# Sparse experts with the tokens stationary and the weights moving, all shared blocks in front, blank rows filled during the attention

## The chip, the cores and the metric

One Trainium2 chip, one core of it. The metric is the device time of one execution of the whole program in microseconds (us).

## What is computed

Two transformer layers on x of 4 x 512 tokens, 256 wide, in float32: each is x + attention, normalised, then + a feed-forward part, normalised. The first attention has 16 heads with a segment memory, the second is a linear attention, the second feed-forward part is a gated one of 704. The change is in the first feed-forward part, a mixture of experts (H = 341):

```python
shared = jax.nn.silu(x @ sw1.T) * (x @ sw3.T) @ sw2.T
probs = jax.nn.softmax(x @ wr.T, axis=-1)
top_p, top_i = jax.lax.top_k(probs, 2)          # of 8 experts
top_p = top_p / jnp.sum(top_p, axis=-1, keepdims=True)
# y = shared + sum over the two chosen experts of top_p * expert(x), each expert a gated part like the shared one
```

## The kernel before, in words

Phases follow each other with a barrier between: norm `n0`, first attention (`attn0_phase`), norm `n1`, experts (`moe_phase`), norm `n2`, second attention, norm, gated part, norm. Products are made from 16-bit halves: x and w are split into a high and a low half, and `three` issues high-high, high-low and low-high into the same float32 bank.

**The expert phase** works on blocks of 128 tokens. There are 16 shared blocks (`"s"`, tokens in their own order, the shared weights) and 39 expert blocks (`"e"`): every token is copied in DRAM to the region of each of its two experts (`x_by_expert`, 8 regions of 2176 rows of 1040 bytes), and a block is 128 rows of one region. 39 is the most that can be needed. `BLOCKS` orders them: 12 shared, 39 expert, 4 shared (`FIRST = 12`).

*Routing.* TensorE makes the logits, ScalarE the exponentials, VectorE (DVE) the two best experts, the place of each token (`places`) and the table of which expert and rows each block has (`table`). These steps hang on the blocks 0 to 5 (`ROUTE`), the rank matmuls on `RANK_AT`. GpSimd (POOL) then copies the rows with indirect DMAs: 16 for first choices (L795), 9 that blank the 128 rows behind each region's last token (L799), 16 for second choices (L804). The row's last words, its destination and its gate, are rewritten by DVE between (`meta`, L1020). SyncE (SP) waits for all of them and loads the blocks (L765).

*Weights.* 27 tiles of 128 x 768 are loaded by SP into a ring of six (L755); ScalarE makes the high half (L908), DVE the low half (L966), or POOL for the tiles in `POOL_TILES` (L785, L789). `LO_EACH` says how many low halves DVE makes behind each block; the first expert product waits for all.

*A block.* Input rows of an expert block are turned by TensorE (L832, four 16-bit turns into one of two banks) and copied out by DVE (L984). In `products` the weights are stationary: for each of three hidden tiles, two halves of the width and three splits, 128 x 128 weights are loaded and 128 columns of tokens move, for `w1` (bank `up`) and `w3` (bank `vp`), 36 matmuls. Hidden units are then on the partitions:

```python
for dst, col in ((up, 0), (vp, KC * P)):
    for h in range(HT):
        for kc in range(KC):
            last = three(dst[i % 2][:, h * P:(h + 1) * P], lambda p: wcol(p, h, col + kc * P, P), ...
```

ScalarE applies SiLU (L914), DVE multiplies (L973), ScalarE makes the high half (L921), DVE the low half (L977), and `down` makes nine matmuls of 256 columns with the hidden tokens stationary (L870). For an expert block the weights' address comes from a register (`weights`, L836). ScalarE scales the result by the gate (L931), POOL scatters it to `y_by_choice` (L808). TensorE's order is a loop: turn block i+3, products of block i+1, down product of block i. At the end SP loads the chosen rows by batch and choice (L774), each behind the addition that frees its buffer, and POOL and DVE add them (L815, L1093).

**The first attention** runs 16 rounds of about 49 us. In the first slots of a round SP loads an eighth of the next weights (`load_weights`, L1262) twice into one buffer: the second load waits until POOL has split the first (`weights`, L1284). After that SP stores the round's output (L1268).

## Time and profile before

| what | us |
|---|---|
| median of 3 runs (1784.05 to 1792.99) | 1787.11 |
| the profiled execution's own time | 1787.03 |
| its span | 1785.2 |
| TensorE busy (matmul) | 1303.1, 73% |
| DVE / ScalarE / POOL busy | 965.2 / 822.5 / 639.0 |
| mean granted clock | 0.85 |

The span in 40 slices (44.6 us each; digits are tenths busy, PEclk tenths of full speed):

```profile
PE   1599999999999999998226269999116666642993
DVE  4466565656566655555366322222456777774336
ACT  5665555656555555554154212223154555535331
POOL 1353444444444423333134711111323444443501
PEclk9899999999999999999658679999555666655997
DMA  2200000000000000000313511110310000000101
```

The first attention is the long run of nines up to about 870 us. The expert phase goes from 928.5 to 1277 us, about slices 21 to 29: a patchy start, a hole, five slices of dense work, a hole. Names with `f_` are the expert phase's, `a_` an attention's, `n_` a norm's. A line such as "L822" is that of the helper `three`, so groups are told apart by tiles: `f_up` and `f_vp` are products, `f_yp` the down product, `f_tx` the turned input.

### The profile page before, as it was taken

What the parts mean: (1) busy time and instruction counts of PE and PEld (TensorE: products, weight loads), DVE (VectorE), ACT (ScalarE), POOL (GpSimd) and SP (SyncE); (2) the same over time, 40 slices, a digit from 0 to 9 for tenths busy, and PEclk for the clock granted to TensorE, in tenths of its full rate; (3) what the DMA queues carried; (4) which work ended last, traced back from release to release, by engine and by line L of the source; (5) the groups of instructions that cost most, each with busy time, mean ns of one, the idle gap of its engine ahead of it and who ended that gap; (6) DMA issues with size and microseconds to landing.
All of it is one profiled execution on the core that took longest, in us unless ns stands there. A gap on an engine that the chain in (4) does not pass through costs nothing. (4 is left out here: it accounts for less than half of the span.)

```text
span 1785.2 us, 38568 instructions
## 1 busy us (share of the span) xinstructions
PE 1303.1 (73%) x14556; PEld 953.3 (53%) x14556; DVE 965.2 (54%) x2426; ACT 822.5 (46%) x1631; POOL 639.0 (36%) x554
## 2 busy tenths in 40 slices
PE   1599999999999999998226269999116666642993
PEld 1367667776677776676215257777113444431551
DVE  4466565656566655555366322222456777774336
ACT  5665555656555555554154212223154555535331
POOL 1353444444444423333134711111323444443501
PEclk9899999999999999999658679999555666655997
DMA  2200000000000000000313511110310000000101
GB/s 88 71 10 14 13 10 9 14 14 13 13 13 10 9 5 4 4 2 5 100 43 110 193 58 54 50 53 25 94 53 1 0 0 0 0 0 21 36 0 47
DMA packets 38049, 56.23 MB, mean 31 GB/s; under 512 B 7533, under 2 KB 30447, under 8 KB 37520
## 3 DMA queue, kind: packets, MB, share of 16 engines
q1 hardware_dynamic: 34064, 44.54, 8.2%
q0 software_dynamic: 3840, 9.66, 1.5%
q8 instruction: 102, 1.67, 0.4%
q14 instruction: 43, 0.35, 0.1%
HBM read 40.33 MB, written 14.76 MB: 31 GB/s over the span
## 5 line engine op out<-in xcount | busy, mean ns | idle before, releaser
L1330 PE MATMUL a_pj<-xt,a_w 128*128 128x512 f16 x768 | 190.6, 386 | 23.4 <-DMA a_beta<-betas 12.9
L1594 ACT ACTIVATE a_ms<-a_mem 128x516 f32<-128x516 f32 x112 | 67.4, 601 | 271.8 <-PE a_mem L1482 271.8
L1330 PEld LDWEIGHTS a_pj<-xt,a_w 128*128 128x128 f16 x768 | 65.8, 99 | 106.0 <-issue 27.6
L1709 DVE RECIPROCAL a_rdk<-a_numk 128x2 f32<-128x2 f32 x112 | 19.0, 170 | 190.7 <-PE a_numk L1467 190.1
L1300 POOL TENSOR_TENSOR a_sm<-a_sm,a_red 128x512 f32<-128x512 f32 x32 | 33.4, 1042 | 207.8 <-DVE a_red L1664 207.8
L973 DVE TENSOR_TENSOR f_hv<-f_vp,f_sil 128x384 f32<-128x384 f32 x55 | 30.6, 557 | 137.2 <-ACT f_sil L914 137.2
L1645 DVE SCALAR_TENSOR_TENSOR a_sg<-a_x,a_ee 128x512 f32<-128x512 f32 x128 | 100.1, 782 | 7.6 <-ACT a_ee L1560 7.2
L914 ACT ACTIVATE f_sil<-f_up 128x384 f32<-128x384 f32 x55 | 26.8, 488 | 161.6 <-PE f_vp L822 161.6
L808 POOL DMA_INDIRECT y_by_choice<-f_yb,f_xg x39 | 38.4, 984 | 175.2 <-ACT f_yb L931 175.2
L1295 POOL TENSOR_TENSOR a_vs<-a_v,a_vs 128x512 f16<-128x512 f32 x64 | 73.6, 1160 | 74.6 <-ACT a_v L1566 74.4
L2006 POOL TENSOR_TENSOR a_sds<-a_sd,a_sds 128x512 f16<-128x512 f32 x51 | 66.1, 1325 | 89.5 <-ACT a_sds L1978 89.5
L1367 PE MATMUL a_pj<-a_w,xt 128*64 128x256 f16 x1536 | 95.7, 274 | 0.9 <-ACT a_x L1558 0.9
L1315 POOL TENSOR_TENSOR a_at<-a_at,a_am 128x512 f32<-128x512 f32 x64 | 81.3, 1272 | 37.6 <-DVE a_at L1683 29.0
L304 PE MATMUL n_pt<-ident,n_hi 128*128 128x128 f16 x96 | 12.4, 310 | 112.0 <-ACT n_hi L248 112.0
L1330 PE MATMUL a_tr<-a_wo,a_att 128*128 128x256 f16 x768 | 90.3, 275 | 4.1 <-DVE a_att L1691 1.6
L1330 PEld LDWEIGHTS a_tr<-a_wo,a_att 128*128 128x128 f16 x768 | 74.5, 99 | 19.8 <-issue 7.0
L1691 DVE TENSOR_TENSOR a_att<-a_tr,a_att 128x256 f16<-128x256 f32 x128 | 48.4, 420 | 67.8 <-ACT a_att L1600 67.8
L285 POOL TENSOR_TENSOR x_sb<-x_sb,n_shift 128x1024 f32<-128x1024 f32 (+1 forms) x16 | 32.1, 2024 | 147.2 <-DVE n_shift L161 147.2
L1560 ACT ACTIVATE a_ee<-a_ee 128x512 f32<-128x512 f32 x128 | 83.7, 654 | 0.0
L1724 DVE SCALAR_TENSOR_TENSOR a_am<-a_numq,a_rdq,a_beta 128x128 f32<-128x128 f32 x256 | 78.0, 346 | 9.5 <-DVE a_rdq L1719 0.9
L1367 PEld LDWEIGHTS a_pj<-a_w,xt 128*64 128x64 f16 x1536 | 80.0, 110 | 6.0 <-ACT a_x L1558 1.4
L1467 PE MATMUL a_numq<-a_ms,a_sg 128*64 128x129 f32 x1024 | 81.5, 277 | 0.7 <-ACT a_ms L1594 0.7
(270 smaller groups left out, 3616.1 us busy)
## 6 DMA issues: line engine op xcount, KB each, us to landing
f_wst<-w_ffn SPq DMA_DIRECT2D x33, 384.0 KB, 4.7
f_xg<-x_by_expert SPq DMA_DIRECT2D x39, 130.0 KB, 2.1
a_wst<-w_attn SPq DMA_DIRECT2D x24, 192.0 KB, 2.4
f_zb<-y_by_choice SPq DMA_DIRECT2D x8, 512.0 KB, 4.3
x_first<-x_turned SPq DMA_DIRECT2D x4, 512.0 KB, 5.7
a_at<-wo_attn SPq DMA_DIRECT2D x1, 2048.0 KB, 12.3
y_attn<-a_yst SPq DMA_DIRECT2D x128, 16.0 KB, 1.5
y<-y_attn SPq DMA_DIRECT2D x4, 512.0 KB, 6.8
```

The source lines that it names most:

```text
L808: pool.indirect_dma_start(z_dram, bass.IndirectOffsetOnAxis(xg[:, e % NX, D:D + 1], 0), yb[:, e % 3], None, bounds_check=2 * TOK - 1, oob_ ...
L1295: pool.tensor_tensor(vs[:, 1, 2 * i:2 * i + 2], v32[:, new.par, 2 * i:2 * i + 2], vs[:, 0, 2 * i:2 * i + 2], ALU.subtract).then_inc(m["vlo ...
L1315: pool.tensor_tensor(at[:, u.par, 2 * t:2 * t + 2], at[:, u.par, 2 * t:2 * t + 2], am[:, t], ALU.add).then_inc(m["at_r"], 1)
L1330: last = pe.matmul(out, wa(i), xa(j), start=start and n == 0, stop=stop and n == 2, skip_group_check=True)
L1367: last = pe.matmul(pj[i % 2][HALF[c], s * 256:(s + 1) * 256], xt[:, p, kc, t0:t0 + SEG], wcol(q, new.k, 2 * KQV + kc * HG * DH + c * 256, ...
L1467: last = pe.matmul(out[HALF[c], h, 0:DH + 1], sg[:, u.par, kind, h, j, c, :], ms[:, c, h, 0:DH + 1] if j else ms0[:, 0:DH + 1], start=h == ...
L1560: act.activation(ee[:, c, :], ee[:, c, :], ACT.Exp, scale=-1.0).then_inc(m["ex_r"], 1)
L1594: act.activation(ms[:, :, :, 0:DH + 1], mem[:, :, :, 0:DH + 1], ACT.Copy).then_inc(m["ms_r"], 1)
L1645: v.scalar_tensor_tensor(sg[:, new.par, kind, h, :, c, :], x32[:, ci, :].rearrange("p (j s) -> p j s", s=SEG), 0.0, ee[:, c, :].rearrange( ...
L1691: last = v.tensor_tensor(att_rows(1, 2 * t + s), att_cols(ATT_BANK[t], s), att_rows(0, 2 * t + s), ALU.subtract)
L1724: last = v.scalar_tensor_tensor(am[:, j // 2, j % 2, h * DH:(h + 1) * DH], numq[:, h, 0:DH], rdq[:, h:h + 1], beta[:, u.k * PAIRS + h, :], ...
L2006: pool.tensor_tensor(sds[:, 1, i, :], sd[:, i, :], sds[:, 0, i, :], ALU.subtract).then_inc(m["sdlo"], 1)
```

## The change

- `products`: tokens stationary (128 x 128), weights moving in slices of 341 columns, 12 matmuls a block. Weights are packed anew: 2132 columns per expert, in three pieces of 682, 682 and 768 (`PIECES`); the `w3` slice begins at an odd column. Tokens are now on the partitions of `up` and `vp`.
- `flip`: a new step on TensorE turns the product `hv` (float32, three turns of 128 x 128 with a float32 identity) into the single bank `ht`; high and low halves are made from there. The order becomes: turn i+3, products i+2, flip i+1, down i. The turned input has one bank instead of two.
- `FIRST = 16`: all shared blocks come before the expert blocks.
- `POOL_TILES` has four tiles instead of five; `LO_EACH` starts at block 4; `ROUTE` counts by `hidden(i + 2)`; `RANK_AT` is 1.
- The nine blanking scatters go. Instead SP copies a blank region from DRAM to DRAM in the first attention, eight whole regions and one of 128 rows, one in each of rounds 0 to 8, between its two weight loads (`FILLS`).
- The second choices' last words are written by POOL, eight tiles at a time (`gates` holds the scaled gates).
- The eight loads of chosen rows go at once, into `xrow` and the weights' ring (`chosen`), each with a semaphore of its own.

```diff
-FIRST = 12
...
+FIRST = TILES
+PIECES = ((0, 2 * HID0), (2 * HID0, 2 * HID0), (4 * HID0, HT * D))
+FAR = 1 << 20
+FILLS = [(r * REGION, REGION) for r in range(E0)] + [(E0 * REGION, P)]
...
-    POOL_TILES = (2, 5, 8, 11, 14)
+    POOL_TILES = (2, 3, 4, 6)
...
-        w = ph.sb("w", [P, E0 + 1, 2, HT, WC], F16)
-        sil = ph.sb("sil", [P, 2, HT * P])
+        w = ph.sb("w", [P, E0 + 1, 2, WT], F16)
+        sil = ph.sb("sil", [P, 2, HID0])
...
+
+        def chosen(r, b):
+            if r:
+                return wst[:].rearrange("p q c -> p (q c)")[:, b * TPB * D:(b + 1) * TPB * D].rearrange(
+                    "p (t d) -> p t d", d=D)
+            return xrow[:, b * TPB:(b + 1) * TPB, 0:D].bitcast(F32)
...
-                    sp.dma_start(wst[:, q % NW], w_dram[e * HT + q % HT]).then_inc(w_in[q % NW], 16)
+                    at0, n = PIECES[q % HT]
+                    sp.dma_start(wst[:, q % NW, 0:n], w_dram[e, :, at0:at0 + n]).then_inc(w_in[q % NW], 16)
...
-                sp.wait_ge(m["scat0"], 16 * TILES)
-                sp.wait_ge(m["scatz"], 16 * (E0 + 1))
-                sp.wait_ge(m["scat1"], 16 * TILES)
+                for i in range(4):
+                    sp.wait_ge(m[f"scat{i}"], 8 * TILES)
...
+                sp.wait_ge(m["w_lov"], NQ - len(POOL_TILES))
+                sp.wait_ge(m["w_lop"], len(POOL_TILES))
                 for b in range(B):
                     for r in range(2):
-                        if b:
-                            sp.wait_ge(m[f"z_add{r}"], b)
-                        sp.dma_start(zb[:, r], src[:, r, b]).then_inc(m[f"z_in{r}"], 16)
+                        sp.dma_start(chosen(r, b), src[:, r, b]).then_inc(z_in[r][b], 16)
...
+                pool.wait_ge(blank_in, 16 * len(FILLS))
...
-                                            None).then_inc(m["scat0"], 16)
-                pool.wait_ge(m["r_zero"], 1)
-                for e in range(E0 + 1):
-                    pool.indirect_dma_start(xs_dram, bass.IndirectOffsetOnAxis(zidx[:, e:e + 1], 0), zsrc[:],
-                                            None).then_inc(m["scatz"], 16)
+                                            None).then_inc(m[f"scat{t // 8}"], 16)
                 pool.wait_ge(m["r_idx1"], 1)
-                pool.wait_ge(m["r_meta1"], 1)
-                for t in range(TILES):
-                    pool.indirect_dma_start(xs_dram, bass.IndirectOffsetOnAxis(idx[:, 1, t:t + 1], 0), xrow[:, t],
-                                            None).then_inc(m["scat1"], 16)
+                for half in range(2):
+                    some = slice(half * 8, half * 8 + 8)
+                    pool.wait_ge(m[f"scat{half}"], 8 * TILES)
+                    pool.tensor_copy(xrow[:, some, D:D + 1], ztab[:, 1, some].unsqueeze(2)).then_inc(m["r_meta1"], 1)
+                    pool.tensor_copy(xrow[:, some, D + 1:D + 2].bitcast(F32),
+                                     gates[:, 1, some].unsqueeze(2)).then_inc(m["r_meta1"], 1)
+                    pool.wait_ge(m["r_meta1"], half * 2 + 2)
+                    for t in range(half * 8, half * 8 + 8):
+                        pool.indirect_dma_start(xs_dram, bass.IndirectOffsetOnAxis(idx[:, 1, t:t + 1], 0), xrow[:, t],
+                                                None).then_inc(m[f"scat{2 + half}"], 16)
...
-                    if e >= 2:
-                        pe.wait_ge(m["xb_r"], e - 1)
+                    if e:
+                        pe.wait_ge(m["xb_r"], e)
                     for q in range(2 * KC):
-                        last = pe.transpose(tx[e % 2][:].bitcast(F16)[:, q * P:(q + 1) * P], xg[:, e % NX, q * P // 2:(q + 1) * P // 2].bitcast(F16),
-                                            ident[:])
+                        last = pe.transpose(tx[:, q * P:(q + 1) * P],
+                                            xg[:, e % NX, q * P // 2:(q + 1) * P // 2].bitcast(F16), ident[:])
...
-                    for dst, col in ((up, 0), (vp, KC * P)):
-                        for h in range(HT):
-                            for kc in range(KC):
-                                last = three(dst[i % 2][:, h * P:(h + 1) * P], lambda p: wcol(p, h, col + kc * P, P),
-                                             lambda p: xt[:, p, kc, e * P:(e + 1) * P] if kind == "s" else
-                                             xb[:, e % 3, p * KC + kc],
-                                             h == 0 and kc == 0, h == HT - 1 and kc == KC - 1)
+                    for dst, col in ((up, 0), (vp, HID0)):
+                        for kc in range(KC):
+                            for n, (p, q) in enumerate(((0, 0), (1, 0), (0, 1))):
+                                last = pe.matmul(dst[i % 2][:, 0:HID0],
+                                                 xt[:, p, kc, e * P:(e + 1) * P] if kind == "s" else
+                                                 xb[:, e % 3, p * KC + kc],
+                                                 wcol(q, kc * 2 * HID0 + col, HID0), start=kc == 0 and n == 0,
+                                                 stop=kc == KC - 1 and n == 2, skip_group_check=True)
                     last.then_inc(m["uv_full"], 1)
 
+                def flip(i):
+                    pe.wait_ge(m["h_ready"], i + 1)
+                    if i:
+                        pe.wait_ge(m["hl_r"], i)
+                    for h in range(HT):
+                        last = pe.transpose(ht[:, h * P:(h + 1) * P], hv[:, i % 2, h * P:(h + 1) * P], ident32[:])
+                    last.then_inc(m["t_full"], 1)
+
                 def down(i, wcol):
-                    pe.wait_ge(m["hh_r"], i + 1)
                     pe.wait_ge(m["hl_r"], i + 1)
                     if i >= 2:
                         pe.wait_ge(m["y_out"], i - 1)
                     for h in range(HT):
                         last = three(yp[i % 2][:, 0:D], lambda p: (hh, hl)[p][:, i % 2, h * P:(h + 1) * P],
-                                     lambda p: wcol(p, h, 2 * KC * P, D), h == 0, h == HT - 1)
+                                     lambda p: wcol(p, 4 * HID0 + h * D, D), h == 0, h == HT - 1)
                     last.then_inc(m["y_full"], 1)
...
                     if 0 <= i + 3 < NB and BLOCKS[i + 3][0] == "e":
...
+                    if 0 <= i + 2 < NB:
+                        if i + 2 == FIRST:
+                            pe.wait_ge(m["r_blocks"], 1)
+                        held[i + 2] = weights(i + 2)
+                        products(i + 2, held[i + 2])
                     if 0 <= i + 1 < NB:
-                        if i + 1 == FIRST:
-                            pe.wait_ge(m["r_blocks"], 1)
-                        held[i + 1] = weights(i + 1)
-                        products(i + 1, held[i + 1])
+                        flip(i + 1)
                     if 0 <= i:
                         down(i, held.pop(i))
...
-                    act.wait_ge(m["h_ready"], i + 1)
+                    act.wait_ge(m["t_full"], i + 1)
...
                         act.wait_ge(m["y_full"], i - 1)
-                    act.activation(hh[:, i % 2], hv[:, i % 2], ACT.Copy).then_inc(m["hh_r"], 1)
+                    act.activation(hh[:, i % 2], ht[:, 0:HT * P], ACT.Copy).then_inc(m["hh_r"], 1)
...
-                for i in range(-1, NB):
-                    ahead = lo_tiles(2 + sum(LO_EACH[:i + 1])) + NW
-                    if i + 1 < NB:
-                        silu(i + 1)
+                for i in range(-2, NB):
+                    ahead = lo_tiles(2 + sum(LO_EACH[:max(i + 2, 0)])) + NW
+                    if i + 2 < NB:
+                        silu(i + 2)
+                    if 0 <= i + 1 < NB:
                         hidden_hi(i + 1)
                     if i >= 0:
                         output(i)
...
-                    v.tensor_tensor(hl[:, i % 2], hv[:, i % 2], hh[:, i % 2], ALU.subtract).then_inc(m["hl_r"], 1)
+                    v.tensor_tensor(hl[:, i % 2], ht[:, 0:HT * P], hh[:, i % 2], ALU.subtract).then_inc(m["hl_r"], 1)
...
+                    own(v.scalar_tensor_tensor(gates[:].rearrange("p r t -> p t r"), top[:, :, 0:2], SCALE,
+                                               bcast(mx[:].unsqueeze(2), P, TILES, 2), ALU.mult, ALU.mult))
+                    v.tensor_copy(xrow[:, :, D:D + 1], ztab[:, 0].unsqueeze(2))
+                    own(v.tensor_copy(xrow[:, :, D + 1:D + 2].bitcast(F32), gates[:, 0].unsqueeze(2)))
...
                         block_in(i + 3)
+                    if 0 <= i + 2 < NB:
+                        hidden(i + 2)
                     if 0 <= i + 1 < NB:
-                        hidden(i + 1)
                         hidden_lo(i + 1)
-                        if i + 1 in ROUTE:
-                            ROUTE[i + 1]()
-                        for _ in range(LO_EACH[i + 1] if i + 1 < len(LO_EACH) else 0):
-                            weight_lo(todo.pop(0))
+                    if i + 2 in ROUTE:
+                        ROUTE[i + 2]()
+                    for _ in range(LO_EACH[i + 2] if 0 <= i + 2 < len(LO_EACH) else 0):
+                        weight_lo(todo.pop(0))
...
-RANK_AT = 2
-META_AT = 8
-LO_EACH = (1, 1, 1, 1, 1, 2, 3, 4, 2, 2, 1, 1)
+RANK_AT = 1
+LO_EACH = (0, 0, 0, 0, 1, 2, 2, 2, 2, 2, 2, 2, 2, 2, 2)
...
                 def load_weights(new, half):
 
+                    if half and new.n < len(FILLS):
+                        to, blank, filled = fill
+                        a, rows = FILLS[new.n]
+                        sp.dma_start(to[a:a + rows, :].rearrange("(p n) w -> p (n w)", p=P),
+                                     blank[:, 0:rows // P * ROW]).then_inc(filled, 16)
```

## Rows read from the trace of the kernel before

**Rows 1.** View by windows (busy us and instructions, PEclk, DMA share, GB/s)

```profile
990.00:1000.00 10.00, 5.76 (x67) 5.12 (x66) 5.71 (x8) 6.55 (x12) 7.95 (x7) 0.84 0.97 337
...
1150.00:1200.00 50.00, 46.72 (x497) 36.28 (x496) 14.52 (x30) 13.78 (x30) 10.16 (x11) 1.00 0.18 53
```

**Rows 2.** Timeline, routing and scatters (start us, us, engine, line, out<-in, idle before)

```profile
968.48 0.17 DVE L1033 CAST f_idx<-f_at 128x16 uint32<-128x16 f32 x1
...
976.31 2.00 POOL L789 TENSOR_TENSOR f_w<-f_wst,f_w 128x768 f16<-128x768 f32 x1
...
978.48 1.15 POOL L795 DMA_INDIRECT x_by_expert<-xrow,f_idx  x1 [0.17 <-issue]
...
1001.35 0.96 POOL L799 DMA_INDIRECT x_by_expert<-f_zsrc,f_zidx  x1 [0.30 <-issue]
...
1033.07 0.96 POOL L804 DMA_INDIRECT x_by_expert<-xrow,f_idx  x1 [0.30 <-issue]
...
1038.77 0.61 PE L832 MATMUL f_tx<-ident,f_xg 128*128 128x128 f16 x4 [37.64 <-DMA f_xg<-x_by_expert]
```

**Rows 3.** Timeline, the start of the first expert block

```profile
1048.37 0.95 DVE L966 SCALAR_TENSOR_TENSOR f_w<-f_wst,f_w 128x768 f16<-128x768 f32 x1
...
1049.53 2.13 PE L822 MATMUL f_up<-f_xb,f_w 128*128 128x128 f16 x18 [2.14 <-issue]
```

**Rows 4.** Timeline, the end of the expert stage, and the same loads elsewhere

```profile
1237.25 1.62 PE L822 MATMUL f_up<-f_xb,f_w 128*128 128x128 f16 x18 [0.34 <-DVE f_hv L973]
...
1245.36 0.46 ACT L931 ACTIVATE f_yb<-f_yp,f_xg 128x256 f32<-128x256 f32 x1
...
1249.97 21.03 SPq L774 DMA_DIRECT2D f_zb<-y_by_choice  x8
...
1275.73 1.23 DVE L1093 TENSOR_TENSOR y<-y,f_zb 128x1024 f32<-128x1024 f32 x1 [5.12 <-POOL y L815]
...
872.75 0.38 SPq L134 DMA_DIRECT2D y<-y_attn  x1
...
885.67 4.02 DVE L149 BATCH_NORM_STATS2 n_stats<-y 128x6 f32<-128x256 f32 x12 [6.42 <-DMA y<-y_attn]
```

**Rows 5.** Timeline of TensorE, shared and expert blocks

```profile
1043.79 0.39 PE L832 MATMUL f_tx<-ident,f_xg 128*128 128x128 f16 x4
...
1044.01 1.17 PE L822 MATMUL f_up<-xt,f_w 128*128 128x128 f16 x18
...
1222.05 0.39 PE L832 MATMUL f_tx<-ident,f_xg 128*128 128x128 f16 x4
...
1222.70 1.69 PE L822 MATMUL f_up<-f_xb,f_w 128*128 128x128 f16 x18 [0.26 <-issue]
...
1225.96 0.41 PE L822 MATMUL f_yp<-f_w,f_hh 128*128 x2
...
1244.59 1.17 PE L822 MATMUL f_up<-xt,f_w 128*128 128x128 f16 x18
...
1246.60 0.38 PE L822 MATMUL f_yp<-f_w,f_hh 128*128 128x256 f16 x2
...
1247.59 1.17 PE L822 MATMUL f_up<-xt,f_w 128*128 128x128 f16 x18
```

**Rows 6.** Timeline, matmuls of 512 columns and weight loads of 32-bit turns, first attention

```profile
69.56 2.76 PE L1330 MATMUL a_pj<-xt,a_w 128*128 128x512 f16 x12
...
823.64 0.42 PEld L1403 LDWEIGHTS a_tr<-a_ident,a_sg 128*128 128x128 f32 x4 [0.58 <-DVE a_at L1683]
```

**Rows 7.** Timeline of SP and POOL in the first attention, and one DMA issue

```profile
71.16 1.04 POOL L1300 TENSOR_TENSOR a_sm<-a_sm,a_red 128x512 f32<-128x512 f32 x1 [6.08 <-DVE a_red L1664]
...
168.61 21.52 SPq L1262 DMA_DIRECT2D a_wst<-w_attn  x2
...
192.26 0.83 POOL L1284 TENSOR_TENSOR a_wst<-a_wst,a_wsc 128x384 f32<-128x384 f32 x1 [2.52 <-DMA a_wst<-w_attn]
...
a_at<-wo_attn SPq DMA_DIRECT2D x1, 2048.0 KB, 12.3
```

More of the change, by code:

```diff
@@ L657, with moe_phase @@
 HT = -(-HID0 // P)
-FIRST = 12
-def moe_phase(nc, name, w_dram, xt, xrow, y, ident, wr_dram, upper_dram, ztab_dram, tab_dram, xs_dram, z_dram):
-    WC = 2 * KC * P + D
+FIRST = TILES
+PIECES = ((0, 2 * HID0), (2 * HID0, 2 * HID0), (4 * HID0, HT * D))
+FAR = 1 << 20
+FILLS = [(r * REGION, REGION) for r in range(E0)] + [(E0 * REGION, P)]
+def moe_phase(nc, name, w_dram, xt, xrow, y, ident, wr_dram, upper_dram, ztab_dram, tab_dram, xs_dram, z_dram, eye_dram,
+              blank_in):
+    WC = HT * D
+    WT = sum(n for _, n in PIECES)
     NW, NX = 6, 8
@@ L720, in moe_phase @@
         yp = [ph.ps(f"yp{i}", [P, 512]) for i in range(2)]
-        tx = [ph.ps(f"tx{i}", [P, 512]) for i in range(2)]
-        rp = tx[0]
+        ht = ph.ps("ht", [P, 512])
+        rp = ph.ps("tx", [P, 512])
+        tx = rp[:].bitcast(F16)
         m = {n: ph.sem(n) for n in (
-            "const_in w_hi w_lov w_lop w_sc c_set wr_hi wr_lo r_logits r_sub r_exp r_own r_hot r_rank r_idx0 r_idx1 r_zero"
-            " r_blocks r_meta1 scat0 scat1 scatz uv_full sil_r h_ready hh_r hl_r y_full y_out tx_full xb_r z_add0"
-            " z_add1 z_in0 z_in1").split()}
+            "const_in w_hi w_lov w_lop w_sc c_set wr_hi wr_lo r_logits r_sub r_exp r_own r_hot r_rank r_idx0 r_idx1"
+            " r_blocks r_meta1 scat0 scat1 scat2 scat3 uv_full sil_r t_full h_ready hh_r hl_r y_full y_out tx_full xb_r z_add0"
+            " z_add1").split()}
         w_in = [ph.sem(f"w_in{i}") for i in range(NW)]
         x_in = [ph.sem(f"x_in{i}") for i in range(NX)]
+        z_in = [[ph.sem(f"z_in{r}_{b}") for b in range(B)] for r in range(2)]
         z_done = [ph.sem(f"z_done{i}") for i in range(3)]
-        eid, ebase, thr, jrow, jstart, zbase, tri = (slice(a, b) for a, b in TAB)
+        eid, ebase, thr, jrow, jstart, tri = (slice(a, b) for a, b in TAB)
         def lo_count(q):
             return sum(1 for i in range(q + 1) if i not in POOL_TILES)
+        def chosen(r, b):
[3 more added lines that the diff above has]
+            return xrow[:, b * TPB:(b + 1) * TPB, 0:D].bitcast(F32)
         def lo_tiles(count):
@@ L1111, in _moe_tables, with _pack_experts @@
     rows = np.broadcast_to(rows[None], (P, rows.size))
-    zbase = np.arange(E0 + 1)[None] * REGION + p[:, None]
+    blank = np.zeros((P, REGION // P, ROW), np.uint32)
+    blank[:, :, D] = FAR
     tri = np.broadcast_to((e[None] <= e[:, None]).reshape(1, -1), (P, E0 * E0))
-    return {"moe_tab": np.concatenate([rows, zbase, tri], axis=1).astype(np.float32),
-            "upper": (p[:, None] < p[None]).astype(np.float16),
+    return {"moe_tab": np.concatenate([rows, tri], axis=1).astype(np.float32),
+            "blank": blank.reshape(P, -1), "upper": (p[:, None] < p[None]).astype(np.float16),
             "ztab": (np.arange(2 * TILES)[None] * P + p[:, None]).astype(np.uint32)}
+def _pack_experts(w1, w3, w2):
+    import numpy as np
+    n, hid, _ = w1.shape
+    up = np.stack([w1, w3], axis=1).reshape(n, 2, hid, KC, P).transpose(0, 4, 3, 1, 2).reshape(n, P, -1)
+    rows = np.zeros((n, HT * P, D), np.float32)
+    rows[:, :hid] = w2.transpose(0, 2, 1)
+    return np.concatenate([up, rows.reshape(n, HT, P, D).transpose(0, 2, 1, 3).reshape(n, P, -1)], axis=2)
 BESIDE = (
@@ L1153, in unit, with attn0_phase @@
     return Unit(n) if 0 <= n < UNITS else None
-def attn0_phase(nc, w_dram, wo_dram, betas, mask_dram, xt, y_dram, ident, eye_dram):
+def attn0_phase(nc, w_dram, wo_dram, betas, mask_dram, xt, y_dram, ident, eye_dram, fill):
     KQV = 2 * HG * DH
```

97 lines of the change are left out of this document (40 added, 57 removed).

## The prediction

> **What bounds the kernel now.** I read the 40 slices first (front.md shows them): TensorE is busy and at full clock through the first attention, and the expert stage from 928 to 1277 us falls into four parts. Shares of the whole span say nothing here; each part has its own limit.
>
> Front. TensorE works on ten of the twelve leading shared blocks while weights arrive; at 990 to 1000 us the DMA engines are 0.97 busy at 337 GB/s, with TensorE 5.8 of 10 us [rows 1]. Then it stands still for 37.64 us, until the first gathered block is there, at 1038.77 [rows 2]. What ends last there is POOL's queue: 41 scatters, the first at 978.48, the last at 1033.07 [rows 2]. The places were known at 968.48; POOL was still making low halves of weights. The first expert product waits once more, for the last low half on DVE, which starts at 1048.37, and begins at 1049.53 [rows 3].
>
> Loop. 38 periods from 1049.53 [rows 3] to 1237.25 [rows 4] are 187.7 us, 4.94 each. TensorE is busy 46.7 of 50 us, DVE 14.5, ACT 13.8, POOL 10.2 of 50, clock 1.00 [rows 1]: TensorE is the bound, nothing else is near. Within a period, turns start at 1222.05 and products at 1222.70: 0.65 us, of which 0.26 is "issue" [rows 5]. A shared block with the same 45 matmuls takes 1247.59 - 1244.59 = 3.00 [rows 5]. So an expert block pays 1.94 more: 0.65 for the turns and their gap, and 1.25 because its 36 short matmuls, each with a weight load at an address in a register, take 1225.96 - 1222.70 = 3.26, 91 ns each, where the shared block's take 1246.60 - 1244.59 = 2.01, 56 ns each [rows 5].
>
> Tail. Last expert output 1245.36, loads of the chosen rows from 1249.97, last addition 1275.73 + 1.23 = 1276.96 [rows 4]. The loads go pair by pair, each behind the additions of the one before. The four trailing shared blocks lie beside this.
>
> **The change, term by term** (positive is saved).
>
> 1. *Scatters.* Nine of 41 go (the blank rows). POOL has only four weight tiles, early ones, so it is free when the places are ready. I take the places at 968.5 as now: three low halves fewer stand ahead of them on DVE, but ACT makes eight tiles ahead of its second SiLU instead of six and two of them wait for POOL, which I call even; ends 4 us either way. Price of a scatter: the first 16, beside weight loads, took 1001.35 - 978.48 = 22.87, or 1.43 each; the other 25 took 31.72, or 1.27 [rows 2]. Weight loads now run beside most of the 32: 1.40. The four small copies on POOL, shown by no row, get 1.5 in all (the first group of eight has long landed when its wait comes; 0.5 to 4). Last scatter at 968.7 + 31 x 1.40 + 1.5 = 1013.6; from last scatter to first turn is 5.7 now (1038.77 - 1033.07 [rows 2]), so the turn is at 1019.3, 19.5 earlier. Is the other work done by then? Ten blocks' products were done when the stall of 37.64 began; five more at 3.0 to 3.1 are 15.5, and the stall leaves 37.64 - 19.5 = 18.1. It just fits; at today's pace in the front it would not (rival B).
>
> 2. *From first turn to first expert product.* Now 10.76 us (1049.53 - 1038.77 [rows 2, 3]), with two shared blocks and the wait for a low half in it. After: one shared block at the lower clock (twelve matmuls of 341 columns, 3.5), then turning and down product of the one before (2.6), turns 1.2: 7.3. Saved 3.5; with term 1 the first expert product is at 1026.6, 23.0 earlier. The four blocks that leave the tail cost nothing here: they fill the stall. Without that cover they would cost 12 us.
>
> 3. *Loop.* 36 matmuls of 128 columns become 12 of 341. Price: 256 columns take (1247.59 - 1246.60)/9 = 0.110 [rows 5]; 512 take (2.76 - 0.17)/12 = 0.216, where 0.17 is the last one's tail (four turns read 0.39 but the next work starts after 0.22) [rows 5, 6]. In between, 341 is 0.144, so 1.73 for twelve. Three 32-bit turns: four loads stand in 0.42, 0.105 each [rows 6], 0.32 and a change-over, 0.37. Down product as now, 0.99. Input turns 0.22 [rows 5]. Sum 3.31; with today's whole gap of 0.43 it is 3.74. The gap comes from a sequencer that is never ahead while pairs are short; now each pair lasts 144 ns against the 91 that it needs, so it gets ahead, but the load of the expert number stays. I take 3.50. Waits: turning block i+1 needs the low half of block i, made one round earlier, and the single bank for input turns is copied (0.42) a round before it is needed; both have more than 1 us. DVE, ACT and POOL need about 1.5, 1.5 and 1.3 per block: covered. Saved 38 x (4.94 - 3.50) = 54.7, giving 133.0.
>
> 4. *Drain.* From last product to last output now 8.11 (1245.36 - 1237.25 [rows 4]); after: 1.7 products, then SiLU, multiply, turning, two halves and down product in a row with their hand-overs, 5.9. Saved 2.2. Last output at 1026.6 + 133.0 + 5.9 = 1165.5.
>
> 5. *Tail.* Output to first load stays 4.61 [rows 4]. Eight loads of 512 KB now go at once; the same eight at the start of the norm went from 872.75 and the last was used at 885.67: 12.9 [rows 4]. POOL's last addition starts when the seventh load is in, so the end is about 15.4 after the first issue; now it is 26.99. Saved 11.6. Additions read other buffers in the same shape: nothing.
>
> 6. *Fills.* Nine copies in DRAM, eight of 2.26 MB (2176 rows of 1040 bytes), go into SP's queue in the first attention, each right behind the first weight load of a round. The next load on that queue is issued 21.2 us later (the pair spans 21.52 [rows 7]), and POOL then waits 2.52 for it [rows 7]. A 2 MB load landed 12.3 us after issue, other loads ahead of it [rows 7], so a fill should be done in 7 to 14. Where it starts behind the start-up loads, POOL's second tile may be some us late against 6.08 of idle before its next work [rows 7]. Cost 1, bounds 0 and 24 (3 in each of eight rounds). It also competes with code loading; that is in the bound.
>
> Sum: 23.0 + 54.7 + 2.2 + 11.6 - 1 = 90.5. The profiled execution took 1787.03 (span 1785.2), the median is 1787.11, so the two agree: 1787.0 - 90.5 = **1696.5 us**.
>
> **A rule against row prices.** The fills: the Trainium skill, "DMA: Bandwidth & Descriptors", under HWDGE ordering, says an engine takes a ring's descriptors in ring order, so the next weight load cannot pass a fill. By that rule a fill slower than its window delays POOL in every round, rival C; the trace shows the window, not the fill.
>
> **Rivals.**
>
> A. *The new matmul form is dearer.* Half the moving slices start at an odd column of 16-bit data and all carry a register address. No row has either in this pair. If the six odd ones take twice 0.144, the period is 4.36: 38 x 0.86 = 33 us less, 1729. For it: register addresses cost 35 ns a pair now. Against: the down product already moves weights by register and takes 4.94 - 0.65 - 3.26 = 1.03, against 0.99 in a shared block [rows 5].
>
> B. *The front is held by its blocks and weight tiles, not by the scatters.* Weights and scatters share DMA engines that were 0.97 busy, and TensorE was 0.576 busy [rows 1], a pace of 3.1/0.576 = 5.4 us a block. Five more blocks are then 27 us, 9 more than the stall leaves, and the last tiles some 3 more: 12 us, 1709. For it: two tiles a block are still to be split. Against: nine fewer scatters in the same queues, and the long routing steps now lie ahead of the low halves.
>
> C. *Fills outlast their window.* At 80 GB/s a fill takes 28 us, POOL waits some 7 more in eight rounds, TensorE perhaps 5 of them: 40 us, 1737. Against: 337 GB/s was reached [rows 1].
>
> D. *Slower: the loop runs at 1.2 GHz.* Place: the expert loop. Turns rise from 4 to 7 a block and TensorE waits on other engines twice more. At the lower level a period is 12 x 0.284 = 3.41 (341 columns at 1.2 GHz) + 0.63 + 1.98 + 0.44 + 0.43 = 6.9, the turns and the down product at twice the prices of term 3: 38 x 1.95 = 74 lost, 37 saved elsewhere less 1: about +38, 1825. It decides from a period of 5.9. Against: at 46.7 busy of 50 the clock was 1.00 [rows 1], and by term 3 the share stays above 0.9. The Trainium skill, "TensorE: Matmul & The Clock Gate", Part 4, says transposes do not count as busy in the same way; that points to D, but turns would be 0.6 of 3.5 us.
>
> E. *Little changes*, because a wait I have not seen sets the loop at its old period and eats the rest: about 1785.
>
> **How the numbers follow.** Forecast 0.74, A 0.08, B 0.07, C 0.06, D 0.03, E 0.02. Low end: period 3.31 (-7), scatters at 1.27 and places 4 early (-8): 1681. High end: period 3.74 (+9), places 4 late, scatters 1.6 (+10), some fill cost (+10), with A or B alone also inside: 1730. Left outside: most of C, D, E. Half a per cent, about what a measurement can tell from no change, is 9 us. Faster 0.95, same 0.02, slower 0.03.
>
> **What the next profile should show.** First turn near 1019 and the stall before it about 10 us; 32 scatters without a break, places near 968; expert blocks every 3.5 us at clock 1.00; after the last output eight loads in one run and an end about 20 us later; in the first attention a DMA slice busy once a round, and POOL's wait for its second tile still 2.5 us, TensorE's share unchanged. Wrong would be: "issue" or a gap of over 0.1 us between products (A), DVE waiting for weights beyond 1019 (B), POOL waiting over 4 us for a weight tile in each round (C), PEclk near 0.5 in the loop (D).

## The result, and the profile after

The kernel after takes 1681.14 us in the median of four runs (1679.93 to 1682.78), the kernel before 1786.92 beside it; the ratio is 0.9404, 95% interval 0.9379 to 0.943. The gain is 106 us; 90.5 were forecast. In a later set of runs (e0) the same kernel took 1680.26 against 1784.90 (five runs, ratio 0.9416, 0.94 to 0.9432). The profiled execution took 1682.78, its span is 1681.0.

The slices of the page (PE busy, PEclk, DMA, in tenths):

```profile
PE   1599999999999999999851488994136676633992
...
PEclk9899999999999999999985698997556656655996
...
DMA  2510122120000000000011372223010000001001
```

The fills show in slices 2 to 9, where DMA reads 51012212 and read 20000000 before, and PE stays at 9 above them. The expert stage ends at slice 28.

The windows that answer to [rows 1] (busy us and instructions of PE, PEld, DVE, ACT, POOL; PEclk, DMA share, GB/s), with the tail as a third:

```profile
990.00:1000.00 10.00, 6.93 (x44) 4.99 (x42) 5.29 (x9) 6.42 (x13) 7.84 (x9) 0.83 0.83 273
1050.00:1100.00 50.00, 50.00 (x429) 40.14 (x428) 21.19 (x46) 20.29 (x47) 15.13 (x16) 1.00 0.26 77
1160.00:1170.00 10.00, 0.00 (x0) 0.00 (x0) 2.45 (x2) 0.00 (x0) 6.23 (x3) 0.50 1.04 341
```

TensorE is now busy 50.00 of 50 us in the loop, where it was 46.72. In the tail the DMA engines are busy all the time (1.04, 341 GB/s).

The front, answering to [rows 2, 3] (start us, us, engine, line, out<-in, idle before):

```profile
956.40 0.44 ACT L937 ACTIVATE f_sil<-f_up 128x341 f32<-128x341 f32 x1
...
966.00 0.17 DVE L1053 CAST f_idx<-f_at 128x16 uint32<-128x16 f32 x1
...
967.13 1.16 POOL L805 DMA_INDIRECT x_by_expert<-xrow,f_idx  x1 [11.68 <-DVE f_idx L1053]
...
1010.23 1.61 POOL L816 DMA_INDIRECT x_by_expert<-xrow,f_idx  x1 [0.30 <-issue]
...
1011.81 1.72 DVE L990 SCALAR_TENSOR_TENSOR f_w<-f_wst,f_w 128x682 f16<-128x682 f32 x2
...
1016.47 0.61 PE L844 MATMUL f_tx<-ident,f_xg 128*128 128x128 f16 x4 [4.84 <-DMA f_xg<-x_by_expert]
...
1021.92 1.03 PE L870 MATMUL f_up<-f_w,f_xb 128*128 x6
```

POOL is idle for 11.68 us ahead of its first scatter: the places now hold it, not its weight tiles. 32 scatters reach from 967.13 to 1010.23, 1.39 a scatter with the four copies in it. The stall ahead of the first turn is 4.84 (37.64 before), and the last two low halves on DVE (x2) end at 1013.5, three us before the turn.

One period of the loop, answering to [rows 5]:

```profile
1097.19 0.39 PE L844 MATMUL f_tx<-ident,f_xg 128*128 128x128 f16 x4
1097.41 1.03 PE L870 MATMUL f_up<-f_w,f_xb 128*128 x6
1098.28 1.04 PE L870 MATMUL f_vp<-f_w,f_xb 128*128 x6
1099.15 0.49 PE L882 MATMUL f_ht<-f_ident,f_hv 128*128 128x128 f32 x3
1099.48 0.38 PE L834 MATMUL f_yp<-f_w,f_hh 128*128 x2
...
1100.47 0.39 PE L844 MATMUL f_tx<-ident,f_xg 128*128 128x128 f16 x4
```

From turn to turn 3.28 us: 0.22 for the input turns, 0.87 and 0.87 for the two sets of six products, 0.33 for the hidden block's turns, 0.99 for the down product. No row carries an idle time. The products of w3, which start at an odd column, take the same 0.87 as those of w1.

The end of the stage, answering to [rows 4]:

```profile
1146.42 1.03 PE L870 MATMUL f_up<-f_w,f_xb 128*128 x6
...
1152.97 0.47 ACT L954 ACTIVATE f_yb<-f_yp,f_xg 128x256 f32<-128x256 f32 x1 [0.97 <-PE f_yp L834]
...
1156.43 0.38 SPq L785 DMA_DIRECT2D xrow<-y_by_choice  x1
...
1158.50 1.36 SPq L785 DMA_DIRECT2D xrow<-y_by_choice  x1
...
1161.28 2.95 SPq L785 DMA_DIRECT2D xrow<-y_by_choice  x1
1164.27 1.32 SPq L785 DMA_DIRECT2D f_wst<-y_by_choice  x1
...
1168.44 5.24 POOL L827 TENSOR_TENSOR y<-y,xrow 128x1024 f32<-128x1024 f32 x2 [0.60 <-DMA xrow<-y_by_choice]
1171.47 4.43 DVE L1104 TENSOR_TENSOR y<-y,f_wst 128x1024 f32<-128x1024 f32 x2 [2.30 <-POOL y L827]
```

The eight loads go at once, and the last addition ends at 1171.47 + 4.43 = 1175.90, 19.5 us after the first load; before it was 27.0.

### The profile page after: what moved, and what is told of

It reads as the page before. It is cut to its first block and busy times, and to the rows that moved or that the text cites. A ratio compares the mean times of both kernels' runs of the same rounds, so it can differ in the third digit from the quotient of the medians.

```text
span 1681.0 us, 35686 instructions
## 1 busy us (share of the span) xinstructions
PE 1251.9 (74%) x13401; PEld 902.9 (54%) x13401; DVE 955.9 (57%) x2422; ACT 816.2 (49%) x1631; POOL 625.8 (37%) x546
## 3 DMA queue, kind: packets, MB, share of 16 engines
q1 hardware_dynamic: 34992, 62.05, 11.7%
## 5 line engine op out<-in xcount | busy, mean ns | idle before, releaser
L1356 PE MATMUL a_pj<-xt,a_w 128*128 128x512 f16 x768 | 192.5, 388 | 21.7 <-DMA a_beta<-betas 12.3
L997 DVE TENSOR_TENSOR f_hv<-f_vp,f_sil 128x341 f32<-128x341 f32 x55 | 28.3, 514 | 102.6 <-ACT f_sil L937 100.5
L1508 PE MATMUL a_mem<-a_dd,a_skr 64*128 64x129 f32 x896 | 80.3, 297 | 1.5 <-DVE a_dd L1738 1.5
L1581 ACT ACTIVATE a_ee<-a_pj 128x512 f32<-128x512 f32 x128 | 77.4, 605 | 5.6 <-issue 3.4
## 6 DMA issues: line engine op xcount, KB each, us to landing
a_at<-wo_attn SPq DMA_DIRECT2D x1, 2048.0 KB, 11.6
```

The source lines that it names most:

```text
L1356: last = pe.matmul(out, wa(i), xa(j), start=start and n == 0, stop=stop and n == 2, skip_group_check=True)
L1508: last = pe.matmul(mem[:, c, h, 0:DH + 1], skr[HALF[c], u.par, h, j, :], dd[HALF[c], h, 0:DH + 1], start=False, stop=False, skip_group_che ...
L1581: act.activation(ee[:, c, :], pj[c][:], ACT.Relu, scale=-1 / WSCALE).then_inc(m["rl_r"], 1)
```

## The experiments

Four questions: what made the old loop slow (e1 to e4, e12), what the order, the scatters, the tail and the fills are worth (e5 to e8), how far one profile differs from another (e0), and whether there is a better version (e9 to e11). Profile times below start at the span's start.

### What made the loop slow: the addresses in registers

**e1: the kernel before, experts fixed in the code.** The same edit makes e2 of the kernel after. Such a kernel leaves out the choice of the expert: block e takes expert e modulo 8, and its output is not the layer's. That holds for e1, e2, e4 and e12. A "pair" is one weight load and its matmul.

```diff
-ev = pe.value_load(eidx[0:1, e:e + 1], min_val=0, max_val=E0)
-return lambda p, h, col, n: w[:, ds(ev, 1), p, h, col:col + n]...
+return lambda p, h, col, n: w[:, e % E0, p, h, col:col + n]
```

> The kernel before with the expert of each block fixed in the code (block number modulo 8), so no register is loaded and no weight address comes from one; the gathered blocks are multiplied by the wrong experts' weights. Theory S (the sequencer's work on register addresses made the loop slow): pairs fall from 91 to the shared block's 56 ns and the gap after the input turns goes, so an expert block costs a shared block's 3.00 plus turns of 0.22: period 3.22 instead of 4.94, 38 x 1.72 = 65 us, about 1722. Rival F (the form: 36 short matmuls with a weight load each are slow whenever they sit in an expert block): period stays near 4.94 and the time near 1787. Half way (only the number's load goes): 4.5, about 1770.

1719.61 us, ratio 0.9629 (0.9607 to 0.9651). Timeline of TensorE, one expert block:

```profile
1102.02 0.39 PE L832 MATMUL f_tx<-ident,f_xg 128*128 128x128 f16 x4
1102.24 1.17 PE L822 MATMUL f_up<-f_xb,f_w 128*128 128x128 f16 x18
1103.25 1.17 PE L822 MATMUL f_vp<-f_xb,f_w 128*128 128x128 f16 x18
...
1105.23 0.39 PE L832 MATMUL f_tx<-ident,f_xg 128*128 128x128 f16 x4
```

The 36 short matmuls take 56 ns each instead of 91, the turns are followed by products after 0.22 instead of 0.65, and the period is 3.21. Theory S holds, rival F falls: the old form with constant addresses is as quick as the new form.

**e2: the kernel after, experts fixed.**

> The kernel after with the expert of each block fixed in the code in the same way. Theory S: with 144 ns a pair the sequencer is ahead all the time, nothing to gain: period 3.28, time within 2 us of the kernel after (1681). Rival R (register addresses still cost something on each pair, hidden in the 0.145 us): period 3.1 to 3.2, 1673 to 1678.

1681.25 us (0.9418, 0.9401 to 0.9435), period 3.28 (turns at 1102.06 and 1105.34). Nothing gained: with pairs of 341 columns the register costs nothing.

**e3: the kernel after, each product cut in three; e4: the same with experts fixed.**

```diff
-for dst, col in ((up, 0), (vp, HID0)):
-    for kc in range(KC):
+for dst, col in ((up, 0), (vp, HID0)):
+    for c0, cn in ((0, 114), (114, 114), (228, HID0 - 228)):
+        for kc in range(KC):
```

> The kernel after, but each product of 341 columns of an expert block is cut in three (114, 114, 113 columns), each with its own weight load; addresses from the register; shared blocks as they were. The same columns, three times the pairs. Theory S: 36 pairs at 91 ns are 3.28 instead of 1.74, and the sequencer is late again after the input turns (0.43): period 5.2, 38 x 1.97 = 75 us slower, about 1756. Rival C (columns and weight loads in the array set the time, not the sequencer): 36 x 0.056 = 2.0, period 3.55, about 1691.

> The thirds of the run before, with the expert of each block fixed in the code. Theory S: 36 pairs at 56 ns are 2.0: period 3.55, 38 x 0.27 = 10 us above the kernel after, about 1691, and 65 us under the same thirds with register addresses. Rival F (short pairs are slow in expert blocks whatever the address): period 5.2, about 1756.

e3 took 1749.81 us (0.9796, 0.978 to 0.9812), e4 1686.27 (0.9431, 0.9415 to 0.9447). TensorE in e3:

```profile
1103.01 0.39 PE L844 MATMUL f_tx<-ident,f_xg 128*128 128x128 f16 x4
1103.66 1.61 PE L872 MATMUL f_up<-f_w,f_xb 128*128 x18 [0.26 <-issue]
1105.17 1.66 PE L872 MATMUL f_vp<-f_w,f_xb 128*128 x18
1106.73 0.52 PE L886 MATMUL f_ht<-f_ident,f_hv 128*128 128x128 f32 x3
...
1108.08 0.39 PE L844 MATMUL f_tx<-ident,f_xg 128*128 128x128 f16 x4
```

Nothing but the cut is new, and the old loop is back: 85 ns a pair ((1106.73 - 1103.66)/36), the same 0.65 from turns to products with the same 0.26 of "issue", period 5.07. In e4:

```profile
1103.20 1.07 PE L871 MATMUL f_up<-f_w,f_xb 128*128 128x114 f16 x18
1104.10 1.08 PE L871 MATMUL f_vp<-f_w,f_xb 128*128 128x114 f16 x18
1105.02 0.50 PE L885 MATMUL f_ht<-f_ident,f_hv 128*128 128x128 f32 x3
```

51 ns a pair and a period of 3.37. Both runs came out 5 to 6 us under what was expected, since 91 and 56 ns were prices of 128 columns. Pairs in ns:

| columns | address in the code | in a register |
|---|---|---|
| 114 | 51 (e4) | 85 (e3) |
| 128 | 56 (e1) | 91 (before) |
| 341 | 145 (e2) | 145 (after) |

**e12: the kernel before, the load of the expert number kept, addresses fixed.** e1 had taken away two things, the load and the addresses.

```diff
 ev = pe.value_load(eidx[0:1, e:e + 1], min_val=0, max_val=E0)
-return lambda p, h, col, n: w[:, ds(ev, 1), p, h, col:col + n]...
+return lambda p, h, col, n: w[:, e % E0, p, h, col:col + n]
```

> The kernel before with the expert number still loaded into a register for every block, but every weight address fixed in the code (block number modulo 8), so only the addresses are gone and the load is kept. Theory S1 (the addresses cost the 35 ns a pair, and the gap after the input turns comes from the sequencer having no lead when it reaches the load): pairs at 56 ns; the load is hidden behind the queue's lead or leaves up to 0.4 of gap: period 3.22 to 3.6. Within it: 3.22 if the load costs nothing by itself, 3.6 if the load makes the gap by itself; in the kernel after, with the load kept, there is no gap, so I expect 3.22 and 1720. Rival (the load costs the whole difference): 4.9, 1785.

1716.31 us (0.9605, 0.9589 to 0.9621):

```profile
1103.86 0.39 PE L832 MATMUL f_tx<-ident,f_xg 128*128 128x128 f16 x4
1104.09 1.17 PE L822 MATMUL f_up<-f_xb,f_w 128*128 128x128 f16 x18
```

0.23 from turns to products, the next turns at 1107.08, period 3.22. The load costs nothing by itself, and without the addresses both the 35 ns a pair and the gap are gone. That the gap comes from a sequencer (the part of an engine that reads its instructions) with no lead left when the load comes is an inference; it fits e3, where the gap is back, and the kernel after, where load and addresses stay and no gap shows.

The traces also say what an address costs. The pages count 38568 instructions before, 37281 in e1 and 37398 in e12. Per expert block that is 33 and 30 fewer: three belong to the load and 30 to the addresses, and the trace has these 30 as register instructions in TensorE's own queue (the views leave them out), one for each new weight address. 24 of them stand among the 36 pairs of the products, because one pair in three takes the address of the pair before. In the loop of the kernel before, a weight load with such an instruction ahead of it starts 124 ns after the load before it (819 cases), one without starts 15 ns after. 24 x 124 + 12 x 15 is 3.16 of the 3.26 us. The products of the kernel after have 8 new addresses in 12 pairs, by the same prices 1.05 us (an estimate) below 1.74 us of matmuls. So the 35 ns are a mean: what costs is each new address, and it shows where the matmuls behind it are shorter. No run changed the number of addresses at the same pairs, so this stays a reading of the traces.

### What the other parts are worth

**e5: twelve shared blocks in front, four behind.**

```diff
-FIRST = TILES
+FIRST = 12
-LO_EACH = (0, 0, 0, 0, 1, 2, 2, 2, 2, 2, 2, 2, 2, 2, 2)
+LO_EACH = (0, 0, 0, 0, 2, 3, 3, 3, 4, 3, 3)
```

> The kernel after with only twelve shared blocks in front and four behind the expert blocks, as before (low halves spread over eleven rounds instead of fifteen). Theory P (in front the shared blocks fill a wait that is there anyway): first expert product about when it is now, 1021.9, since scatters set it; four blocks of 3.06 come behind the expert blocks, but the loads and additions of the chosen rows lie beside them, so what is added is 4 x 3.06 less what of drain and tail they cover (the chosen rows need 23 us after the last expert output): last expert output moves out by 0 to 3, end 0 to 4 us later: 1681 to 1685. Rival Q (the four blocks cost their full length): 12 us later, 1693. Rival Q2 (fewer blocks in front bring the first expert block forward by a few us): 1676 to 1680.

1685.29 us (0.9432, 0.9404 to 0.9461), 4 above the kernel after; two of its four runs (1679.76 and 1681.43) are no slower than that kernel. The first turn:

```profile
1021.59 0.61 PE L844 MATMUL f_tx<-ident,f_xg 128*128 128x128 f16 x4 [21.90 <-DMA f_xg<-x_by_expert]
```

The stall is 21.90 instead of 4.84 (7.99 in e0): the four blocks had filled it, and what they filled was paid already. First product to last output is 133.9 instead of 131.1 us, since the products of two shared blocks now lie between the last expert block's and its down product. Theory P holds: nothing near the 12 us of rival Q. The intervals overlap, so the times alone do not show the 4 us; the trace shows 2.8 of them here.

**e6: no fills; POOL scatters the blank rows between the two sets, as before.**

> The kernel after without the nine fills; the blank rows are scattered by POOL in nine indirect transfers between the two sets, as before. Theory: nine scatters at 1.39 are 12.5 us on the path to the first expert block; the first attention gets its 1.5 us back: stall ahead of the first turn 17 instead of 4.84, 1692. Rival (the front is held by its blocks and low halves, the last of which ends at 1013.5, so the first turn at 1016.5 has only 3 us of scatters ahead of it): the same 12.5 us come in full here too, since delay is added and not taken; the two differ only if the fills cost much more than 1.5: then 1681 or less.

1691.66 us (0.9491, 0.946 to 0.9522):

```profile
964.91 1.16 POOL L813 DMA_INDIRECT x_by_expert<-xrow,f_idx  x1 [10.63 <-DVE f_idx L1065]
...
1026.28 0.61 PE L856 MATMUL f_tx<-ident,f_xg 128*128 128x128 f16 x4 [18.89 <-DMA f_xg<-x_by_expert]
```

First scatter to first turn 61.4 us, 49.3 in the kernel after: 12.0 for nine scatters, 1.34 each, all of it on the path. Against e0's 50.8 it is 10.6; the times differ by 10.5.

**e7: the loads of the chosen rows chained again.**

```diff
 for r in range(2):
+    if b:
+        sp.wait_ge(m[f"z_add{r}"], b)
     sp.dma_start(chosen(r, b), src[:, r, b]).then_inc(z_in[r][b], 16)
```

> The kernel after with the loads of the chosen rows chained as before: each pair of loads waits for the additions of the pair before (buffers of their own stay). Theory: from the first load to the end of the last addition it takes the 27.0 us of the kernel before instead of 19.5: 7.5 slower, 1689. Rival (the loads queue behind one another anyway, nothing is won by issuing them at once): within 2 us, 1681 to 1683. My forecast's own term was 11.6: 1693.

1689.33 us (0.9463, 0.9445 to 0.948). SP's queue:

```profile
1156.99 0.38 SPq L787 DMA_DIRECT2D xrow<-y_by_choice  x1
1157.42 0.50 SPq L787 DMA_DIRECT2D f_wst<-y_by_choice  x1
1163.95 0.36 SPq L787 DMA_DIRECT2D xrow<-y_by_choice  x1
```

From first load to the end of the additions 1184.2 - 1157.0 = 27.2, as before the change. Unchaining is worth 27.2 - 19.5 = 7.7 us (8.5 against e0's 18.7), not the 11.6 of my term.

**e8: each fill three times, two of them into a tensor that nobody reads.**

> The kernel after with each fill issued three times, the second and third into a scratch tensor that nobody reads: 6.6 MB a round. A fill landed in 9.8 us (median), the next weight load on the queue is issued some 21 us after. Theory W (a fill costs nothing while it fits its window): three need about 28 us, so the weight load behind them lands some 7 to 12 us late in eight rounds; POOL waits 2.5 for it now and has 6 us of idle before its next work, so 1 to 6 us reach TensorE a round: 8 to 50 us slower, POOL's wait for a weight tile 8 to 14 in these rounds. Rival V (loads pass the fills: the queue's engines take them side by side): POOL's wait stays near 2.5 and the time within 3 us, 1681 to 1684.

1687.58 us (0.9469, 0.9443 to 0.9496), 6 above the kernel after. POOL in the first attention:

```profile
74.78 0.83 POOL L1313 TENSOR_TENSOR a_wst<-a_wst,a_wsc 128x384 f32<-128x384 f32 x1 [15.84 <-DMA a_wst<-w_attn]
106.60 0.83 POOL L1313 TENSOR_TENSOR a_wst<-a_wst,a_wsc 128x384 f32<-128x384 f32 x1 [2.55 <-DMA a_wst<-w_attn]
151.97 0.83 POOL L1313 TENSOR_TENSOR a_wst<-a_wst,a_wsc 128x384 f32<-128x384 f32 x1 [3.73 <-DMA a_wst<-w_attn]
202.49 0.83 POOL L1313 TENSOR_TENSOR a_wst<-a_wst,a_wsc 128x384 f32<-128x384 f32 x1 [4.55 <-DMA a_wst<-w_attn]
```

Rival V falls. The weight load issued at 58.96, 15 us behind the three fills of the first round, came 15.8 us later instead of 2.5: it did not pass them. The Trainium skill ("DMA: Bandwidth & Descriptors", HWDGE ordering) says that each DMA engine takes the descriptors of a ring in ring order, and the trace agrees. In the next two rounds the weight load is issued 26 and 38 us behind the fills, and POOL waits 2.55 and 3.73 (3.75 at that place before the change). In the five rounds from 177 to 373 us it is issued 20.5 to 21.4 us behind them, and POOL waits 3.79 to 5.70, where the kernel after has 2.5 to 2.6: three fills, 6.8 MB, outlast those windows too, by 1 to 3 us. In the kernel after a fill lands in 9.8 us (median of eight; the first, beside the start-up loads, 16.2), and POOL waits 2.47 and 2.50 us for the two weight tiles behind the first two. Theory W has the right mechanism and, with 8 to 50 us for 8 to 14 us of waiting a round, too high a price.

### How far profiles differ, and a better version

**e0: the kernel after again; e9: ACT's weight tiles limited; e10: and DVE makes both additions of the last quarter; e11: and the fills one round later.**

```diff
 # e9
-while q < min(ahead, NQ):
+while q < min(ahead, {-2: 5, -1: 8}.get(i, NQ), NQ):
 # e10, POOL
-for b in range(B):
+for b in range(B - 1):
 # e11
-if half and new.n < len(FILLS):
+if half and 1 <= new.n <= len(FILLS):
...
-a, rows = FILLS[new.n]
+a, rows = FILLS[new.n - 1]
```

> The kernel after, unchanged, on the same chip as the three that follow, to compare them with and to see how far the end of the first attention moves from one profile to another: 1681 plus or minus 1; the end of the first attention between 865.5 and 870.5, since six profiles with the fills range over 865.79 to 871.81.

> The kernel after with ACT's high halves limited at the start of the expert stage: five before its second hidden block and eight before its third, not eleven at once; now the second SiLU waits from 946.15 to 956.40 behind nine weight tiles. Theory L (the places hang on that wait): first scatter 32.6 us after the stage's start instead of 36.84, the whole chain of scatters 4 earlier, and the stall ahead of the first turn hardly changes because TensorE's work moves forward too: 1677. Rival M (DVE has 31 us of routing work and the stage's low halves to do, and TensorE has 16 blocks to do by then): nothing, 1681.

> The limit of the run before, and DVE makes both additions of the last quarter of the chosen rows instead of leaving one to POOL. DVE needs 1.23 for one, POOL 2.6, and DVE's last addition waits for POOL's last: the end of the additions 2.5 us earlier, from 19.5 to 17.0 after the first load; with theory L 1674.5. If the last load sets the end (rival), at most 1 is won.

> The two edits of the run before, and the nine fills begin one round later (rounds 1 to 9), away from the loads of the start. Theory A (what the fills cost is the collision at the start: with three fills a time, POOL waited 15.8 us once and hardly more than before in the other rounds): 1 to 2.5 us faster than the run before, end of the first attention near 866. Rival B (their cost is spread over the rounds, or is nothing): no difference.

| kernel | us, median of 5 | lowest to highest | ratio (95%) |
|---|---|---|---|
| e0 | 1680.26 | 1679.48 to 1680.46 | 0.9416 (0.94 to 0.9432) |
| e9 | 1679.77 | 1673.97 to 1681.36 | 0.9404 (0.9383 to 0.9425) |
| e10 | 1676.81 | 1674.59 to 1679.16 | 0.9394 (0.9376 to 0.9412) |
| e11 | 1674.58 | 1673.68 to 1676.67 | 0.9389 (0.9372 to 0.9406) |

The limit does little. The second SiLU comes 19.0 us after the stage's start instead of 26.0 in e0, yet the first scatter is 35.2 us after the stage's start instead of 36.7, and the first expert product 91.7 us after it, where e0 has 93.9 and the first profile of the kernel after 91.6. Rival M describes it: theory L had the scatter at 32.6, so something else comes next, and two profiles of one kernel differ by more than the edit gives. What comes next was not looked for.

The tail of e10:

```profile
1169.87 1.23 DVE L1108 TENSOR_TENSOR y<-y,f_wst 128x1024 f32<-128x1024 f32 x1 [2.30 <-POOL y L825]
1171.08 1.22 DVE L1105 TENSOR_TENSOR y<-y,xrow 128x1024 f32<-128x1024 f32 x1
1172.34 1.22 DVE L1108 TENSOR_TENSOR y<-y,f_wst 128x1024 f32<-128x1024 f32 x1
```

From first load to the last addition's end it takes 18.2 us, in e9, which differs by this edit alone, 18.3: of the 2.5 us expected next to nothing came, as the rival said. But the next norm starts 21.7 after the first load instead of 23.5. These 1.8 us come from the step between the stages, which took 3.5 us instead of 5.2 now that POOL is done earlier. That this is why was not tested.

e11 is the best version: 5.7 us under e0 on the same chip, and its slowest run is below e0's fastest. How much of it is the fills' delay stays open: e11 is 2.2 under e10, but their runs overlap, and theory A's premise, that three fills hardly hold POOL up after the start, does not stand (e8). The first attention's last store came ready at 865.07 in e11, and between 864.66 and 871.81 (mean 867.9) in nine profiles of kernels with the nine fills from the first round, between 865.55 and 868.72 (mean 866.8) in four without any. By the means the nine fills cost 1 us, which is less than the spread within either group, so the profiles do not tell it from nothing. The expectation of e0 (865.5 to 870.5) was already missed by its own 864.66.

## Why the prediction was right and where it was wrong

The direction, the main mechanisms and every part's sign were right; the forecast was 15 us too high and the low end, 1681, lay where the measurement came out (1681.14; 1680.5 by the ratio). Against the profiled executions, term by term (us saved):

| term | forecast | measured | from |
|---|---|---|---|
| 1 and 2, up to the first expert product | 23.0 less 1 for fills | 27.6 | 1049.53 to 1021.92 |
| 3, loop | 54.7 | 63.2 | 187.7 against 1146.42 - 1021.92 = 124.5 |
| 4, drain | 2.2 | 1.6 | 8.11 against 6.55 |
| 5, output to first load | 0 | 1.2 | 4.61 against 3.46 |
| 5, tail | 11.6 | 7.5 | 26.99 against 19.47 |
| step to the norm, and all behind it | 0 | 3.1 | 104.2 of span less the rest; the step is 1.1 of it (6.35 against 5.25) |

Of the 15.3 us of miss these spans hold 13.7. Terms 1, 2, 3 and the two rows forecast at 0 were 18.4 too low, drain and tail 4.7 too high; that the sum came no further off is luck.

**The step that failed is term 3's gap.** "It gets ahead, but the load of the expert number stays. I take 3.50": the load was given 0.19 of a gap on top of 3.31. It costs nothing (e2 and e12, and no idle row in the loop after). The argument for a sequencer that gets ahead was right and should have been followed to its end: 0. What is left is 3.31 less 0.04, since the hidden block's turns take 0.33 and not 0.37: the period 3.276. 38 x 0.224 = 8.5 us, more than half of the miss. The other prices of term 3 (0.144 for 341 columns, 0.99, 0.22) were met within 1 ns to 0.01 us.

**Terms 1 and 2** were mis-sized by 5.6 in all, the 1 for the fills included. Some of that is this profile's own: the first expert product comes 91.6 us after the stage's start here and 93.9 in e0. The places came at 966.00, not 968.5, although the stage began 1.7 later. The price of a scatter was right: 1.39 with the copies, where 1.40 plus 1.5 in all was taken; e6 shows nine of them to be worth 12.0. The first turn was 2.8 early; from there to the first expert product it took 5.45 instead of 7.3, because the down product and the turns already ran at full clock. Rival B fell: TensorE worked 6.93 of 10 us in the front instead of 5.76, and its blocks were done 4.84 before the first turn. The cover of the four moved blocks was real (e5).

**Term 5** was too good: 12.9 us for eight loads of 512 KB came from a stretch of another stage. Here the eighth load is issued 7.8 us after the first (1164.27), and the loads land late: the fifth 9.9 us after its issue, which starts POOL's third addition at 1168.44, and the seventh 10.0 after its own, 14.9 us after the first issue. The forecast's 15.4, less an addition on POOL (2.34) and one on DVE (1.23), had it there at about 11.7; that is 3.2 of the 4.1 missed. POOL comes free at the same moment, so the trace does not tell its queue from the load. The rest is on DVE: its third addition runs beside POOL's fourth and takes 3.3 us instead of 1.23, and the last one follows it.

**The fills** (1 taken) cost 1 by the means. The window that I used, 21.2 us, was that of a later round; the first two are 15.5 (43.33 to 58.85) and 31.4 (64.95 to 96.37). The first fill just fills its window, the others have room; e8 shows that three at a time overrun the first window by some 13 us and the later narrow ones by 1 to 3.

**Rivals.** A is refuted: products at odd columns cost the same 0.87. B fell, as said under terms 1 and 2. Of C the order in the queue holds (e8), but one fill lands in 9.8 us and not in 28, so POOL's waits stayed at 2.5. D did not come: the clock was 1.00 in the loop, with 7 of 28 matmuls a block being turns. E did not come either.

**The low end** failed with the gap. It took 3.31 as the least period and let only two terms move. Had the period's low end been 3.28 and drain, load distance and the rest of the kernel been given 2 us each, it would have been near 1674.

## What to carry over

Price an operation in a loop by what its sequencer must do for it, not only by its columns: short matmuls whose weight address stands in a register cost 35 ns more each on the mean of this loop, and the same work with long moving slices costs nothing more. Count the new addresses, not the pairs alone. Here 63 of 104 us came from that, not from less work in the array: constant addresses in the old loop (e1) gave 66.9. When an argument says that a lead will absorb a gap, take the whole gap or name what is left of it. A bulk copy behind a queue's own loads cost next to nothing here as long as the next load was issued after it had landed; check the first, narrowest window by itself.

## What the runs showed of the hardware

A pair of weight load and matmul of 128 columns goes at 56 ns with the address in the code. The Trainium skill ("TensorE: Matmul & The Clock Gate", Back-to-back issue gap) gives about 81 ns for a stream of such pairs, and about 131 for 512 columns, where [rows 6] come to 216. The measurement decides. Loading the expert number into TensorE's register once a block was not seen in the time at all (periods 3.21 and 3.22, e1 and e12). Eight loads in one run slow SP's issue from the fifth on (0.5 us an issue, then 1.3 to 2.95 in the rows at 1158.50 to 1164.27). An addition of 128 x 1024 on DVE takes 1.23 us alone and 3.3 beside one on POOL (the row at 1171.47, where e10 has 1.23 and 1.22).
